# First loads reordered, batch 0 normalised beside the weight products, and identity matmuls in TensorE's waits at the ends of two attentions

### Which function is being tuned?

```python
def attn_a(x, wq, wk_down, wv_down, wk_up, wv_up, wo):   # 8 heads, 2 kv heads, head 128, latent 32
    q = (x @ wq).reshape(B, T, 2, 4, 128)
    k_lat = (x @ wk_down).reshape(B, T, 2, 32)
    v_lat = (x @ wv_down).reshape(B, T, 2, 32)
    k = einsum('bkhl,ld->bkhd', k_lat, wk_up)
    v = einsum('bkhl,ld->bkhd', v_lat, wv_up)
    probs = softmax(causal(einsum('bqhrd,bkhd->bhrqk', q, k) * 128 ** -0.5))
    return einsum('bhrqk,bkhd->bqhrd', probs, v).reshape(B, T, 1024) @ wo

def attn_b(x, wq, wk, wv, wo):                           # 2 heads of 64, rotary positions on q and k
    ...

def ffn(x, Wr, Wg, Wu, Wd):                              # 8 experts, top 2, inner width 512
    k_scores, k_ids = top_k(softmax(x @ Wr.T), 2)
    combine = one_hot(k_ids) weighted by k_scores / (sum + eps)
    h = relu(einsum('td,efd->etf', x, Wg)) * einsum('td,efd->etf', x, Wu)
    return einsum('te,etd->td', combine, einsum('etf,edf->etd', h, Wd))

x = x + attn_a(layernorm(x)); x = x + ffn(layernorm(x))
x = x + attn_b(layernorm(x)); x = x + ffn(layernorm(x))
```

### Which lines change?

The load stage fetches batch 0 of x, the identity and the two masks; six small constants and the rest of x are fetched behind the weights of attention a. The norm of batch 0 (its statistics and the normalised tiles) is computed in the block that folds the weights. TensorE gets 40 identity products ahead of those weight products. A table FILL_EDGE gives counts of identity products for FIRST and AFTER, which had none. The allocations of xn, xT, ln and three semaphores and the helper `normalise` are moved up for that.

```diff
--- before.py
+++ after.py
@@ -148,18 +148,13 @@
                 causal, before = sb("causal", [P, P], on=on), sb("before", [P, P], on=on)
                 loaded, converted = sem("loaded"), sem("converted")
                 x_src = io["x"].rearrange("b (t p) d -> p (b t) d", p=P)
-                loads = [(causal[:], io["causal"]), (before[:], io["before"]), (ident[:], io["ident"]),
-                         (x[:, 0:TPB, :], x_src[:, 0:TPB, :]),
-                         (router[:], io["router"]), (rank_rev[:], io["rank_rev"].rearrange("p (e t) -> p e t", e=E)),
-                         (carry[:], io["carry"].rearrange("p (e t) -> p e t", e=E)), (region[:], io["region"]),
-                         (pad[:], io["pad"]), (dest[:], io["dest"])]
+                loads = [(x[:, 0:TPB, :], x_src[:, 0:TPB, :]), (ident[:], io["ident"]), (causal[:], io["causal"]),
+                         (before[:], io["before"])]
                 with nc.Block(no_gpsimd_drain=True) as block:
                     @block.sync
                     def _(sp):
                         for dst, src in loads:
                             sp.dma_start(dst, src).then_inc(loaded, 16)
-
-                        sp.dma_start(x[:, TPB:, :], x_src[:, TPB:, :]).then_inc(x_rest, 16)
                         sp.wait_ge(loaded, 16 * len(loads))
 
                     @block.vector
@@ -243,7 +238,23 @@
                 v = T("v", [P, 2, TPB * G, DV if A else 2 * DV])
                 ones_c = T("ones_c", [P, DV]) if A else None
                 w_in, w_ps, w_done = N("w_in"), N("w_ps"), N("w_done")
+                xn_ready, ln_step, ln_turn = N("xn_ready"), N("ln_step"), N("ln_turn")
+                xn, xT = T("xn", [P, TPB, D]), T("xT", [P, SEQ])
+                ln = norm_scratch(T)
+
+                def normalise(dve, slot, out, tiles, done):
+                    for t in range(TPB):
+                        col = slot * TPB + t
+                        ins = dve.tensor_scalar(out(t), flat(x[:, bass.ds(tiles + t, 1), :]), ln["mean"][:, col:col + 1],
+                                                ln["rstd"][:, col:col + 1], ALU.subtract, ALU.mult)
+                    ins.then_inc(done, 1)
+
                 if A:
+                    rest_in = N("rest_in")
+                    rest = [(region[:], io["region"]), (router[:], io["router"]),
+                            (rank_rev[:], io["rank_rev"].rearrange("p (e t) -> p e t", e=E)),
+                            (carry[:], io["carry"].rearrange("p (e t) -> p e t", e=E)),
+                            (pad[:], io["pad"]), (dest[:], io["dest"])]
                     with ExitStack() as raws:
                         wq_t, wo_r = sb("wq_t", [P, HA, D], on=raws), sb("wo_r", [P, HA, D], on=raws)
                         wku, wvu = sb("wku", [P, DA], on=raws), sb("wvu", [P, DA], on=raws)
@@ -256,10 +267,17 @@
                             def _(sp):
                                 for dst, src in loads:
                                     sp.dma_start(dst, src).then_inc(w_in, 16)
+                                for dst, src in rest:
+                                    sp.dma_start(dst, src).then_inc(rest_in, 16)
+                                x_src = io["x"].rearrange("b (t p) d -> p (b t) d", p=P)
+                                sp.dma_start(x[:, TPB:, :], x_src[:, TPB:, :]).then_inc(x_rest, 16)
+                                sp.wait_ge(rest_in, 16 * len(rest))
 
                             @block.vector
                             def _(dve):
                                 dve.memset(ones_c[:], 1.0)
+                                norm_stats(dve, ln, [(0, 0)], chain(dve, ln_step, 0))
+                                normalise(dve, 0, lambda t: xn[:, t, :], 0, xn_ready)
 
                                 dve.wait_ge(w_ps, 1)
                                 dve.tensor_scalar(wq[:], ps_wq[:, 0:QR * P], HDA ** -0.5, None, ALU.mult).then_inc(w_done, 1)
@@ -267,6 +285,8 @@
 
                             @block.tensor
                             def _(pe):
+                                for _ in range(40):
+                                    pe.matmul(ps_wq[:, 0:P], ident[:], ident[:], start=True, stop=True)
                                 pe.wait_ge(w_in, 16 * len(loads))
                                 for h in range(HA):
                                     pe.matmul(ps_wq[:, bass.ts(h, DA)], wq_t[:, h, :], wku[:], start=True, stop=True)
@@ -386,6 +403,12 @@
                     FILL = {("prep", 0): 5, ("exp", 0): 3, ("prep", 1): 2, ("fin", 0): 3, ("prep", 3): 2, ("pv", 0): 4,
                             ("pv", 1): 7, ("route", 0): 5, ("route", 1): 4, ("max", 0): 8, ("route", 2): 4, ("max", 1): 6,
                             ("max_t", 0): 9}
+                if A:
+                    FILL_EDGE = {FIRST: {("max", 0): 36},
+                                 AFTER: {("bcast", 1): 40, ("fin", 0): 5, ("route", 0): 45, ("route", 1): 3, ("route", 2): 32}}
+                else:
+                    FILL_EDGE = {FIRST: {("prep", 0): 70, ("max", 0): 60},
+                                 AFTER: {("fin", 0): 45, ("route", 0): 50, ("route", 1): 4, ("route", 2): 32}}
                 NEXT = ("prep", "stack", "v", "max", "max_t")
                 NOW = ("exp", "pv")
                 ROUTED = ("fin", "r_norm", "route", "choose", "scatter", "free")
@@ -394,9 +417,9 @@
                     def takes_part(s):
                         what, h = s
                         if what == "stats":
-                            return part == FIRST if h == 0 else True
+                            return part == FIRST and not A if h == 0 else True
                         if what in ("norm", "add"):
-                            return part == FIRST if h == 0 else part <= MID
+                            return part == FIRST and not A if h == 0 else part <= MID
                         if what in ("sums", "recip"):
                             return START <= part <= END
                         if what in ("scale", "rows", "bcast"):
@@ -451,6 +474,7 @@
                     n, r = b + 1, b - 1
                     steps = order(part)
                     rounds = [s for s in steps if is_round(s)]
+                    fills = FILL_EDGE.get(part, FILL)
 
                     def open_round(s):
 
@@ -476,14 +500,14 @@
                         if preps:
                             pe.wait_ge(m_free, free + at[preps[-1]][1] + 1)
                         wait(pe, y_free, pvs)
-                        for _ in range(FILL[s]):
+                        for _ in range(count):
                             pe.matmul(ps_y[:, 0:P], ident[:], ident[:], start=True, stop=True, skip_group_check=True)
 
                     for s in steps:
                         what, h = s
                         g = h * G // H
-                        if s in FILL and START <= part <= END:
-                            fill(s)
+                        if s in fills:
+                            fill(s, fills[s])
                         if is_round(s):
                             open_round(s)
                         if what == "prep":
...
```

More of the change, by code:

```diff
@@ L281, in attention @@
                              (sel_raw[:], io["select"].rearrange("k h p -> k (h p)"))]
-                xn, xT = T("xn", [P, TPB, D]), T("xT", [P, SEQ])
                 q_hi, q_lo = T("q_hi", [P, 2 if A else 1, SEQ], F32R), T("q_lo", [P, 2 if A else 1, SEQ], F32R)
@@ L300, in attention @@
                     y_sum = T("y_sum", [P, YC, SEQ])
-                ln = norm_scratch(T)
                 if A:
@@ L319, in attention @@
                 ps_y, ps_m = psum(f"y{kind}", on), psum(f"m{kind}", on)
-                xn_ready, ln_step, ln_turn = N("xn_ready"), N("ln_step"), N("ln_turn")
                 m_full, m_free = N("m_full"), N("m_free")
@@ L469, in open_round, with fill @@
                             wait(pe, m_free, free)
-                    def fill(s):
+                    def fill(s, count):
                         earlier = steps[:steps.index(s)]
@@ L663, in dve_body @@
                     route_chain = {}
[L665 to L670, removed]
                     def over_e(t):
@@ L705, in dve_body @@
                                 dve.wait_ge(m_full, full + at[("prep", 0)][0] + 1)
-                            normalise(0, lambda t: xn[:, t, :], m * TPB, xn_ready)
+                            normalise(dve, 0, lambda t: xn[:, t, :], m * TPB, xn_ready)
                         elif s == ("prep", 0) and part == FIRST:
@@ L771, in dve_body @@
                                 dve.tensor_copy(rows[:, k, :, D].bitcast(I32), dest[:, k, bass.ds(r * TPB, TPB)])
-                            normalise(1, lambda t: rows[:, 0, t, 0:D], r * TPB, r_normed)
+                            normalise(dve, 1, lambda t: rows[:, 0, t, 0:D], r * TPB, r_normed)
                         elif what == "route" and h == 1:
```

### What does the profiler show before the change?

The page is one execution under the profiler, slowest core; times in us unless marked ns, Lnnn a source line. Parts: engine busy times, 40 slices in busy tenths (PEclk is TensorE's granted clock), DMA queues, the critical chain, the costliest instruction groups (busy, mean ns, idle before and its releaser), DMA issues. The chain is left out here.

```text
span 1351.4 us, 24670 instructions
## 1 busy us (share of the span) xinstructions
PE 1120.1 (83%) x7498; PEld 882.5 (65%) x7498; DVE 799.9 (59%) x2543; ACT 446.9 (33%) x1009; POOL 420.6 (31%) x530
## 2 busy tenths in 40 slices
PE   1789999999998449999973889888898429999990
PEld 1466676666666339999962666776667328999880
DVE  2645675675573346666646456666556446666665
ACT  0043433344333125555530221122212005555550
POOL 0032424434432223333331124332433222333330
PEclk9699999999998669999996999999989759999995
DMA  4233133123220011111113221322202011111116
GB/s 122 67 84 76 34 75 92 47 64 91 56 59 12 18 50 46 47 45 47 46 41 105 63 48 32 79 71 71 63 17 63 18 42 39 47 46 46 48 37 187
DMA packets 84667, 79.01 MB, mean 58 GB/s; under 512 B 17748, under 2 KB 62307, under 8 KB 84545
## 3 DMA queue, kind: packets, MB, share of 16 engines
q1 hardware_dynamic: 71680, 58.49, 17.9%
q0 software_dynamic: 8640, 16.87, 3.8%
q10 hardware_dynamic: 4224, 2.10, 0.5%
HBM read 28.57 MB, written 21.05 MB: 37 GB/s over the span
## 5 line engine op out<-in xcount | busy, mean ns | idle before, releaser
L1164 POOL DMA_INDIRECT by_token<-sb_y_out,sb_to_row x142 | 139.5, 982 | 300.4 <-DVE sb_y_out L1156 283.9
L480 PE MATMUL ps_yb<-sb_ident 128*128 128x128 f32 x896 | 121.6, 283 | 26.5 <-ACT sb_y_sum_b L651 21.8
L480 PEld LDWEIGHTS ps_yb<-sb_ident 128*128 128x128 f32 x896 | 107.9, 193 | 36.8 <-issue 21.5
L1141 DVE TENSOR_TENSOR sb_h_lo<-ps_eh,sb_h_hi 128x512 fp32r<-128x512 f32 x142 | 98.2, 692 | 52.1 <-ACT sb_h_hi L1124 52.1
L480 PE MATMUL ps_ya<-sb_ident 128*128 128x128 f32 x752 | 106.8, 288 | 9.4 <-DVE sb_q_lo_a L728 4.7
L1147 DVE SCALAR_TENSOR_TENSOR sb_h<-ps_eg,sb_up 128x512 f32<-128x512 f32 x142 | 98.2, 692 | 25.1 <-PE ps_eg L1103 7.2
L480 PEld LDWEIGHTS ps_ya<-sb_ident 128*128 128x128 f32 x752 | 95.5, 199 | 22.0 <-DVE sb_q_lo_a L728 10.9
L884 POOL DMA_INDIRECT gathered<-sb_rows_b,sb_at_row_b x64 | 62.5, 977 | 137.6 <-DVEq L825 120.5
L1110 PEld LDWEIGHTS ps_ey<-sb_w_down,sb_h_hi 128*128 128x128 f32 x568 | 87.7, 190 | 14.7 <-issue 3.3
L1091 PE MATMUL ps_eh<-sb_ident,sb_h 128*128 128x128 f32 x568 | 93.5, 288 | 2.9 <-DVE sb_h L1147 2.9
L1110 PE MATMUL ps_ey<-sb_w_down,sb_h_hi 128*128 x568 | 91.8, 284 | 2.7 <-DVE sb_y_out L1156 2.7
(11 more groups left out here) (316 smaller groups left out, 2576.9 us busy)
## 6 DMA issues: line engine op xcount, KB each, us to landing
sb_xg<-gathered SPq DMA_DIRECT2D x142, 64.5 KB, 1.8
sb_q_stack_a<-sb_q_hi_a SPq DMA_DIRECT2D x64, 128.0 KB, 2.4
sb_w_raw_a<-in_w_ffn SPq DMA_DIRECT2D x24, 256.0 KB, 2.8
sb_q_stack_a<-sb_q_lo_a SPq DMA_DIRECT2D x32, 128.0 KB, 2.4
sb_parts_b<-by_token SPq DMA_DIRECT2D x16, 256.0 KB, 3.5
sb_q_stack_b<-sb_q_hi_b SPq DMA_DIRECT2D x32, 128.0 KB, 2.3
sb_q_stack_b<-sb_q_lo_b SPq DMA_DIRECT2D x32, 128.0 KB, 2.4
sb_parts_out<-by_token SPq DMA_DIRECT2D x16, 256.0 KB, 4.8
```

Of the source, the lines that this page charges most:

```text
L480: pe.matmul(ps_y[:, 0:P], ident[:], ident[:], start=True, stop=True, skip_group_check=True)
L1141: dve.tensor_tensor(h_lo[:, k, :], ps_h[:], h_hi[:, k, :].bitcast(F32), ALU.subtract).then_inc(hl_done, 1)
L1164: pool.indirect_dma_start(by_token, bass.IndirectOffsetOnAxis(ap=to_row[:, k:k + 1], axis=0), y[:, k, :], None, bounds_check=2 * TOKENS - ...
```

### How long did it take before?

| what | value |
|---|---|
| time, median of 3 runs | 1347.11 us (1346.26 to 1355.77) |
| the profiled execution: its own time | 1353.16 us |
| the profiled execution: span | 1351.4 us |
| PE busy | 1120.1 us (83%) |
| PEld busy (weight loads) | 882.5 us (65%) |
| DVE busy | 799.9 us (59%) |
| ACT busy | 446.9 us (33%) |
| POOL busy | 420.6 us (31%) |
| mean granted PE clock | 0.917 |

### What was expected?

First loads were taken to bound the start, idle waits and a half TensorE clock the ends of each attention. Savings of 14 + 1 + 2 + 3 + 3 + 1 = 24 us gave 1323 us, range 1315 to 1333.

### What happened to the run time?

Change in run time: +0.63%.

| | before | after |
|---|---|---|
| median of 7 runs each | 1352.48 us (1346.26 to 1355.77) | 1363.48 us (1357.58 to 1366.89) |
| ratio after / before | | 1.0063 (95% interval 1.0032 to 1.0094) |
| profiled execution: its own time, span | 1353.16, 1351.4 us | 1357.58, 1355.8 us |
| PE busy | 1120.1 us (83%) | 1208.6 us (89%) |
| DVE busy | 799.9 us | 798.7 us |

What follows compares the result with a forecast made beforehand.

Steps and rivals of the forecast that it cites:

- about 15 at the start: Kernel start: 14 us from earlier weight loads and the norm moved under them, 1 more from products and projections at full clock.
- 9 from a TensorE that keeps its clock at the ends of the attentions: About 2 us in attention a's maxima, 3 at its tail; 2.2 and 0.7 at b's start, net 1 at its tail.
- the price of one fill: Every stretch of fills: one identity product costs 0.14 us at full clock, read from 10 in 1.38.
- The price at half clock: TensorE at half clock: 0.27 us for a 128-column pass, read from 4 in 1.09.
- 8.2 were written down ahead of attention b's maxima: Attention b's first maxima: 60 fills take 8.2 us and fit into 10.73 us of idle time.
- way to slower: Low clock, 0.27 us a fill, every gap overrun, some 48 us against 14: 1380 us; over 1% slower 0.03.
- 14 us saved up to batch 0's transposes: Kernel start: batch 0's transposes begin at about 17.5 us instead of 31.73.
- 1 more from the full clock: Kernel start: products and projections at full clock give 1 us; VectorE's memset and cast hold the projections.
- its three terms: Weights' arrival at 12.2 us: issue from about 5.7, 1.1 MB at 237 GB/s, about 2 us until a load lands.
- not 13: Kernel start: the 40 fills start near 5.7 us at the slow rate and should end near 13.
- The clock's worth: Ends of both attentions: fills bring the clock back from half, saving time in maxima, projections, transposes and output products.
- the experts still start cold: Expert stages: they still start cold; no saving was counted there.

### Why was the prediction wrong?

**What was forecast.** 1323 us, 24 us less than the 1347.11 us that three runs of the kernel before had given: about 15 at the start, 9 from a TensorE that keeps its clock at the ends of the attentions. Over seven runs each the kernel became 0.6% slower instead, 1363.48 us against 1352.48.

**The step that failed: the price of one fill** (a fill is a product of the fp32 identity with itself that keeps TensorE at work while it would wait). The prediction took 0.14 us for a fill at full clock, from a row with 10 instructions in 1.38 us. Those ten were five fills: the kernel's table asks for 5 at that place, and an fp32 product of 128 x 128 shows as two TensorE instructions. A fill costs 0.22 us at full clock (60 fills in 13.3 us) and on average 0.26 to 0.27 us where the clock first has to come back (40 in 10.4 us, 45 in 12.3 us); in a shorter stretch the slow beginning weighs more (22 in 7.1 us, 0.32 each, in the kernel with half the counts). The price at half clock, 0.27 us, had come from transposes, which are one instruction each, and so it was no price of a fill either. The stretches of fills lasted far longer than counted: 13.3 us where 8.2 were written down ahead of attention b's maxima (60 times the prediction's own 0.14 us are 8.4), and 17.6 us ahead of its first transposes, for which the normalised tiles were ready 6.0 us before the fills ended. The Trainium skill, page "FP8 and Floating Point Precision", section "TensorE Precision Notes", says that true fp32 takes four passes through the array; the rows agree, 0.22 us for an fp32 fill against 0.06 us for the same fill in bf16.

**The main cause, and what shows it.** The fills of the full fp32 counts outlast the waits that they stand in. In the traces TensorE does its instructions in the order of the program, so such a fill delays the real product behind it, and the chain of VectorE, GpSimd and DMAs that hangs on it. Read from the trace against the moment when the data was ready (where a DMA ends the wait, ahead of the maxima and of the product that spreads attention a's reciprocals, that moment is estimated with the length of the same wait in the trace before), the delays are 2.4, 4.2, 3.8 and 2.7 us in attention a and 6.0, 2.4, 5.6, 4.9 and 2.7 us in attention b, 35 us in all. The stretches with fills at the attentions' ends grew by only 19.7 us, so the full clock gave back some 15 (an estimate, the difference of the two); 12.1 us were saved at the start. Without the new fills the kernel was faster than before, ratio 0.9894; with the attentions' fills alone and the old loads it was slower, 1.0102; with every new count halved and nothing else touched it took 1328.68 us, ratio 0.9784. Five stretches hold the long fills, those ahead of the first maxima apart: each attention's last round, the way from it to the first product of the experts, and the way from experts 1 to attention b's first transposes. Together they took 122.2 us before and 144.2 us with the change, 144.1 us with the attentions' fills and the old loads, but 121.8 us without the new fills, 117.0 us with half of them and 121.3 us with as many in bf16.

**The way to slower was named with the wrong condition.** The prediction's way to slower was a clock that stays low under the fills, at 0.27 us each. The overrun came as described there, but with the clock up: 45 fills took 10.05 us in attention a's tail, where the granted clock was 1.00.

```profile
449.00:458.50 9.50, 9.50 (x87) 9.50 (x86) 5.28 (x29) 0.00 (x0) 0.61 (x1) 1.00 0.01 2
```

This is the row of the windows view for that stretch (stretch, length, busy time of PE, PEld, DVE, ACT and POOL, granted clock, DMA share, GB/s): PE is busy for all of it, at full clock, with 87 fill instructions in 9.50 us. So a right price at full clock was enough to see that 45 of them don't fit into 6 to 7 us.

**The start was right in kind and nearly in size.** Forecast were 14 us saved up to batch 0's transposes and 1 more from the full clock; they came 12.2 us earlier (31.73 to 19.54). The weights were there at 13.06 us in the kernel without fills, where 12.2 was forecast (its three terms add up to 12.3); the 40 fills ended at 15.9 us, not 13. With 20 fills the transposes came at 16.39 us, 15.3 us earlier than before.

**The clock's worth was met in sum only by luck.** With the counts halved, so that each stretch of fills lasts about what was counted for the full number, the kernel came to a ratio of 0.9784; the forecast was 0.982 of the time before. But the parts are not those of the forecast, which had 9 us for the clock at the attentions' ends and nothing for the stages of the experts. Between the profiled executions without new fills and with half of them, 16.9 us apart, 2.5 us lie in front of the first copy of transposed tiles, 3.9 in attention a's last round, 1.0 in attention b's last round, and next to nothing (0.5 us or less either way) in the other places with fills: 4.4 us for the attentions' ends together. 3.3 us lie in experts 1 and 3.4 in experts 2, which have no new fills, and 3.5 more, net, in the middle rounds of the two attentions, which have none either: those of attention a took 368.6 us with half the counts and 371.7 to 376.8 us in the five other traces. Why is not known; one execution was traced of each. Attention a's first maxima gained nothing with half the counts (33.90 us from the copy of batch 0's transposed tiles to the first negated maxima, against 33.66 before), since the clock fell again while they ran; with the full counts it took 15.97 instead of 18.35 us from the first product of the maxima to the first negated maxima, and they began 2.4 us late.

### What carries over to other kernels?

Count the instructions of a row against the code before pricing one: where the code asks for 5 and the row says x10, the mean of the row is half a product. A stretch of fills that keeps the clock up has to end before its wait does, in the time it takes at the clock that it will find. What it ends late is lost to the product behind it, less what the full clock gives back (here 35 us, and by estimate some 15 given back). How early it may end, no single idle time tells: transposes behind fp32 fills were still fast after 1.74 and 2.39 us of idle time (0.63 us), those behind bf16 fills slow after 5.91 us (1.09 us), but at the start, behind 20 fills and the weight products, they were slow after 1.22 us (1.08 us). The duration of the product behind the fills is what to look at.

### What did the runs show of the hardware that was not expected?

The granted clock in the profile reads 1.00 from the first microsecond on, but the first products ran at the slow rate: the 16 weight products took 3.62 us with nothing ahead of them and 1.87 us behind 40 fills. In the kernel before it still reads 1.00 in 34:38, where two instructions of 128x512 took 1.91 us, against 1.02 us at full clock in attention b. So at the start of these traces a granted clock of 1.00 says nothing; the duration of a known product does.

The clock also fell while TensorE was at work nearly all the time. In attention a's first maxima, in the kernel after:

```profile
40.00:44.00 4.00, 3.78 (x23) 2.51 (x21) 4.00 (x11) 0.00 (x0) 1.04 (x2) 1.00 0.43 111
46.00:48.00 2.00, 2.00 (x9) 1.40 (x9) 1.70 (x5) 0.00 (x0) 0.00 (x0) 0.50 0.00 0
```

TensorE was busy for 3.78 of 4.00 us, then for 1.83 of 2.00 us at 0.98, and then the clock was at 0.50. What the fall depends on, these runs don't show.

A cold start of the expert stages costs up to some 3.5 us more in one trace than in another, and the runs don't settle when. From its first product to its last transpose of tokens, experts 1 took 200.95 us before, 200.91 us after and 200.96 us with half the counts, 202.62 us with bf16 fills, and 204.29 us without fills and 204.49 us with the fills alone; experts 2 took 204.87 us before, 204.69 us without fills and 204.92 us with bf16 fills, and 201.56, 201.29 and 201.30 us in the three kernels with fp32 fills ahead of it. The size goes with how long the clock stayed down: in the twelve such stages of the six traces it was back within 6 us of the first product of the stage wherever the stage took 200.9 to 201.6 us, still at 0.50 up to 12 us behind it wherever it took over 204 us, and back between 8 and 10 us in the one of 202.62 us. For experts 2 before, it was still 0.51 in 1115:1120, more than 9 us after the first product, and after, 0.93 in 1117:1122:

```profile
1115.00:1120.00 5.00, 4.44 (x16) 3.87 (x17) 2.12 (x6) 1.39 (x3) 0.00 (x0) 0.51 0.05 13
```

```profile
1117.00:1122.00 5.00, 3.51 (x18) 2.34 (x17) 2.59 (x7) 1.91 (x5) 0.00 (x0) 0.93 0.05 13
```

The prediction had left this stage out (it said that the experts still start cold). Whether the fills of the last round help it stays open: experts 2 was short in the three kernels with fp32 fills ahead of it and long in the others, but experts 1 shows both durations with and without them.
